# A one-core decoder layer: first attention's exponentials kept in f32, multiplied in four 32-column tiles, sums passed through DRAM, output product one step later

## The diff under test

The f16 tiles are dropped. The exponentials stay in one f32 tile, and with a stationary tile of 32 columns (eight value columns and two of ones for the denominators, 22 unused) each 512 columns of them go to another quarter of the output partitions. VectorE copies the result out, SyncE stores it to DRAM in four transfers and loads it back as numerators and, repeated over the four latents, as denominators; VectorE takes the reciprocal and the product, which is the transposed context. The output product, x1, its statistics and the centered x1 move from phase 3 to phase 4, a step later, x is loaded a second time for the residual, and the maxima's way through DRAM is issued by ScalarE. The order of work in every engine's step is changed.

```diff
-                def p3_high(n, u, k):
...
-                    nc.scalar.copy(p0h[:, cols], p0[:, cols]).then_inc(s[f"p0h_{k}"], 1)
...
-                def p3_low(n, u, k):
...
-                    nc.vector.tensor_tensor(p0l[:, cols], p0[:, cols], p0h[:, cols], ALU.subtract).then_inc(s[f"p0l_{k}"], 1)
...
+                def p3_out(n, u):
...
+                    sp.wait_ge(s["pvs"], done(n, u))
+                    sp.nop(nofuse=True)
+                    for t in range(4):
+                        sp.dma_start(c_scr[u][8 * t:8 * t + 8].rearrange("h r q -> r h q"),
+                                     pvs[u][32 * t:32 * t + CROWS, :].rearrange("r (h q) -> r h q", h=8)).then_inc(c_out[u], 16)
+                def p3_in(n, u):
+                    sp.wait_ge(c_out[u], nth(n, 4))
...
+                    sp.dma_start(num[:],
+                                 c_scr[u][:, 0:2 * LAT, :].rearrange("h (j b) q -> h j (b q)", b=2)).then_inc(c_in[u], 16)
+                    sp.dma_start(den[:], c_scr[u][:, 2 * LAT:CROWS, :].rearrange("h b q -> h (b q)").unsqueeze(1)
+                                 .broadcast_to([H, LAT, P])).then_inc(c_in[u], 16)
...
+                def p3_sums(n, u):
+                    dve.wait_ge(s["pv0"], done(n, u))
...
+                    nc.vector.tensor_copy(pvs[u][:], M[1][:]).then_inc(s["pvs"], 1)
...
+                def p3_ctx(n, u):
+                    dve.wait_ge(c_in[u], nth(n, 2))
+                    nc.vector.reciprocal(rden0[:], den[:]).then_inc(s["rden0"], 1)
...
+                    nc.vector.tensor_tensor(ctxT[:], num[:], rden0[:], ALU.mult).then_inc(s["ctxT"], 1)
...
                 if n[1] is not None:
                     p1_qc(n[1], 1 - r)
+                if n[4] is not None:
+                    p4_x1(n[4], r)
+                if n[0] is not None:
+                    p0_norm(n[0], r)
                 if n[2] is not None:
                     p2_max(n[2], r, 0)
...
                 if n[3] is not None:
+                    p3_sums(n[3], 1 - r)
                 if n[5] is not None:
                     p5_stats(n[5], 1 - r)
+                if n[4] is not None:
+                    p4_max(n[4], r)
+                if n[4] is not None:
+                    p4_rmat(n[4], r)
...
+                if n[1] is not None:
                     p2_max(n[1], 1 - r, 1)
+                if n[3] is not None:
+                    p3_ctx(n[3], 1 - r)
+                if n[4] is not None:
+                    p4_values(n[4], r)
                 if n[4] is not None:
                     p4_x2(n[4], r)
...
                 def p2_scores(n, u, k):
...
+                    if k == 0 and has(n, u, 1):
+                        pe.wait_ge(s["e0_0"], done(n, u, 1))
...
+                def p3_values(n, u):
...
+                    pe.wait_ge(s["cbd"], done(n, u))
+                    pe.wait_ge(s["e0_1"], done(n, u))
+                    pe.wait_ge(s["e0_0"], done(n, u))
+                    for t in (2, 3, 0, 1):
+                        ins = mm(M[1][32 * t:32 * t + 32, :], cbd[u][:], p0[:, 512 * t:512 * t + 512], start=True, stop=True)
+                    ins.then_inc(s["pv0"], 1)
```

More of the change, by code:

```diff
@@ L25 @@
 BF16 = mybir.dt.bfloat16
-F16 = mybir.dt.float16
 ALU = mybir.AluOpType
@@ L43 @@
 KALL = KROWS + NPART
-LN_TOP = 15 * 0.6931471805599453
+CROWS = 2 * (LAT + 1)
 WIDE = 2 * 512
@@ L126, in decoder @@
         ctile = two("ctile", [P, 2, S], BF16)
-        cbd = two("cbd", [P, NPART, 2, LAT + 1], BF16)
+        cbd = two("cbd", [P, 32])
         cst = two("cst", [P, P], BF16)
@@ L134, in decoder @@
         p0 = sb("p0", [P, H * S])
[L135 to L140, removed]
+        pvs = two("pvs", [P, 512])
+        zero = sb("zero", [P, 1])
+        num = sb("num", [P, P])
+        den = sb("den", [P, P])
+        rden0 = sb("rden0", [P, P])
         ctxT = sb("ctxT", [P, P])
@@ L168, in decoder @@
         q_scr = [nc.dram_tensor(f"q_scr{u}", (2 * NPART, P, S), BF16, kind="Internal").ap() for u in range(2)]
+        c_scr = [nc.dram_tensor(f"c_scr{u}", (H, CROWS, S), F32, kind="Internal").ap() for u in range(2)]
         m_scr = [nc.dram_tensor(f"m_scr{u}", (2 * NPART * HP, P), BF16, kind="Internal").ap() for u in range(2)]
@@ L178, in decoder @@
         st1 mv1 ve1 rs1 xn xT xnT x0b qc_ps qc qh qr qm ql cbd ctile qT qpart cstT cst
-        a0_0 a0_1 mx0_0 mx0_1 mh0 mr0 mm0 ml0 mT0 mx0T b0_0 b0_1 e0_0 e0_1 p0h_0 p0h_1 p0l_0 p0l_1 p0l_pool
-        pv5 pv0 rden0 ctxn ctxTa ctxTb ctx_lo ctx_hi
-        o x1 st2 mv2 ve2 rs2 nmean2 x1c gv g v xa mx1 nmx1 ex_0 ex_1 pT e1 rmat skip pv1 rden1 pvn x2T
+        a0_0 a0_1 mx0_0 mx0_1 mh0 mr0 mm0 ml0 mT0 mx0T b0_0 b0_1 e0_0 e0_1
+        pv0 pvs rden0 ctxT
+        o x1 st2 mv2 ve2 rs2 nmean2 x1c gv g v xa mx1 nmx1 ex_0 ex_1 pT_0 pT_1 e1_0 e1_1 rmat skip pv1 rden1 pvn x2T
         x2 st3 mv3 ve3 rs3 x2s ffn x2b y ffn_half y_half"""
@@ L184, in decoder @@
         ld_x = [sem(f"s_xin{u}") for u in range(2)]
+        ld_r = [sem(f"s_xres{u}") for u in range(2)]
         ld_c = [sem(f"s_cin{u}") for u in range(2)]
@@ L187, in decoder @@
         q_in = [sem(f"s_qin{u}") for u in range(2)]
+        c_out = [sem(f"s_cout{u}") for u in range(2)]
+        c_in = [sem(f"s_cback{u}") for u in range(2)]
         m_out = [sem(f"s_mout{u}") for u in range(2)]
@@ L262, in p0_load, with p2_load @@
                     sp.nop(nofuse=True)
-                    sp.wait_ge(s["x0b"], done(n, u, 2))
-                    sp.nop(nofuse=True)
                     sp.dma_start(xin[u][:], x_d[bass.ds((n * 2 + u) * P, P), :]).then_inc(ld_x[u], 16)
[L267 to L279, removed]
+                def p2_load(n, u):
+                    if has(n, u, 2):
+                        sp.wait_ge(s["x1"], done(n, u, 2))
+                        sp.nop(nofuse=True)
+                    sp.dma_start(x0b[u][:], x_d[bass.ds((n * 2 + u) * P, P), :]).then_inc(ld_r[u], 16)
                 def p1_out(n, u):
                     if has(n, u, 2):
-                        sp.wait_ge(q_in[u], nth(n - 1, 6))
+                        sp.wait_ge(q_in[u], nth(n - 1, 2))
                         sp.nop(nofuse=True)
@@ L299, in p1_in @@
                         rows = q_scr[u][NPART * b:NPART * (b + 1)].rearrange("a (j h) q -> (a j) (h q)", j=LAT)
-                        for part in range(NPART):
-                            r0 = 64 * b + part * NPART * LAT
-                            sp.dma_start(qst[u][r0:r0 + NPART * LAT, :], rows).then_inc(q_in[u], 16)
+                        sp.dma_start(qst[u][64 * b:64 * b + KROWS, :],
+                                     rows.unsqueeze(1).broadcast_to([NPART * LAT, NPART, H * S])).then_inc(q_in[u], 16)
+                def p3_out(n, u):
+                    if has(n, u, 2):
+                        sp.wait_ge(c_in[u], nth(n - 1, 2))
+                        sp.nop(nofuse=True)
+                    sp.wait_ge(s["pvs"], done(n, u))
+                    sp.nop(nofuse=True)
+                    for t in range(4):
[3 more added lines that the diff above has]
+                    sp.wait_ge(c_out[u], nth(n, 4))
+                    sp.nop(nofuse=True)
+                    if has(n, u, 1):
+                        sp.wait_ge(s["ctxT"], done(n, u, 1))
+                        sp.nop(nofuse=True)
+                    sp.dma_start(num[:],
+                                 c_scr[u][:, 0:2 * LAT, :].rearrange("h (j b) q -> h j (b q)", b=2)).then_inc(c_in[u], 16)
+                    sp.dma_start(den[:], c_scr[u][:, 2 * LAT:CROWS, :].rearrange("h b q -> h (b q)").unsqueeze(1)
+                                 .broadcast_to([H, LAT, P])).then_inc(c_in[u], 16)
                 def p5_store(n, u):
@@ L319, in step @@
                     p0_load(n[0], r)
+                if n[2] is not None:
+                    p2_load(n[2], r)
                 if n[1] is not None:
                     p1_out(n[1], 1 - r)
-                if n[2] is not None:
-                    p2_out(n[2], r)
+                if n[3] is not None:
+                    p3_out(n[3], 1 - r)
                 if n[1] is not None:
                     p1_in(n[1], 1 - r)
-                if n[2] is not None:
-                    p2_in(n[2], r)
+                if n[3] is not None:
+                    p3_in(n[3], 1 - r)
                 if n[5] is not None and last(n[5], 1 - r):
@@ L421, in p1_values @@
                         pool.wait_ge(s["pv0"], done(n, u, 2))
-                    for b in range(2):
-                        ins = nc.gpsimd.tensor_tensor(cbd[u][:, :, b, 0:LAT], qcp[:, :, P:P + LAT], half5[:, :, b, :], ALU.mult)
-                    ins.then_inc(s["cbd"], 1)
+                    nc.gpsimd.tensor_tensor(cbd[u][:, 0:2 * LAT].rearrange("p (j b) -> p j b", b=2),
+                                            qc[:, P:P + LAT].unsqueeze(2).broadcast_to([P, LAT, 2]), half2[:], ALU.mult)\
+                        .then_inc(s["cbd"], 1)
                 def p2_split(n, u):
@@ L492, in step @@
```

(144 more changed lines are left out.)

166 lines of the change are left out of this document (50 added, 116 removed).

## The computation

```python
C_q = x @ Wq_d + bq_d                                   # 12 latents
C_kv = x @ Wkv_d + bkv_d                                # 4 latents
q = (C_q @ W_qk + b_qk).reshape(b, s, 32, 4)
scores = einsum('bqhd,bkd->bhqk', q, C_kv) / sqrt(4)
attn = softmax(scores, axis=-1)
V = (C_kv @ Wv_u + bv_u).reshape(b, s, 32, 16)
out = einsum('bhqk,bkhd->bqhd', attn, V).reshape(b, s, 512) @ Wo + bo
...
x = x + attn_ref(layernorm(x), ...)
x = x + xattn_ref(layernorm(x), ctx_1024, ...)
x = x + ffn_ref(layernorm(x), ...)
```

## The kernel as it stood

| what | value |
|---|---|
| median of three runs | 327.04 us |
| profiled execution: time, span | 328.44 us, 326.7 us |
| busy TensorE, VectorE, ScalarE, GpSimd | 280.2, 217.9, 181.8, 171.7 us |
| ScalarE f16 cast p0h, 128x1024 (L616) | 32 times, mean 1048 ns |
| VectorE residue p0l (L811) | 32 times, mean 956 ns |
| TensorE values of the first attention (L1104) | 256 matmuls, 18.5 us busy |
| chain of waits by engine | POOL 22%, PE 16%, DVE 14%, issue 14%, ACT 6% |

### Its profile

How to read it: one execution, slowest core, us unless ns; L and a number is a source line. 1 busy time by engine, 2 the same in 40 slices (tenths; PEclk the granted TensorE clock), 3 DMA queues, 4 the chain that set the end, 5 groups by cost and what they waited for, 6 DMA issues and landing times.

```text
span 326.7 us, 8512 instructions
## 1 busy us (share of the span) xinstructions
PE 280.2 (86%) x2901; PEld 187.8 (57%) x2901; DVE 217.9 (67%) x404; ACT 181.8 (56%) x401; POOL 171.7 (53%) x374
## 2 busy tenths in 40 slices
PE   4597676878899999999999999999999999898785
PEld 3454454646566666566656665666566656555554
DVE  5304144458758787878787878787878786766633
ACT  2220245363838585858585848484848484937340
POOL 5303425362737575757575757575757575625122
PEclk9999599589979999999999999999999999999999
DMA  5850302110212222122222222222222212010000
GB/s 133 206 180 8 108 12 55 37 43 21 63 67 52 76 55 77 52 76 55 75 52 74 52 74 52 74 52 76 52 74 52 74 21 77 13 43 3 32 34 32
DMA packets 31404, 20.17 MB, mean 62 GB/s; under 512 B 22429, under 2 KB 24750, under 8 KB 31378
## 3 DMA queue, kind: packets, MB, share of 16 engines
q1 hardware_dynamic: 28770, 18.25, 20.1%
q10 hardware_dynamic: 2608, 1.58, 1.6%
HBM read 13.67 MB, written 6.16 MB: 61 GB/s over the span
## 4 chain that ended last, share of the span: by engine, by line
POOL 22%; PE 16%; DVE 14%; issue 14%; ACT 6%; DMA 1%; POOLq 1%; ACTq 1%; DVEq 0%; SPq 0%
POOL p0l L447 6%; PE bank L1130 4%; ACT p L609 3%; DVE st L821 3%; DVE x L819 3%; DVE pv L795 3%; POOL nmx L464 2%; PE bank L1012 2%; PE bank L1120 2%; PE bank L1203 2%; PE bank L1104 2%; PE wide L1162 2%; POOL rs L381 2%; POOL qcp L407 2%; POOL qr L403 2%
## 5 line engine op out<-in xcount | busy, mean ns | idle before, releaser
L1203 PE MATMUL bank<-weff,x2T 128*128 128x512 f32 x120 | 60.5, 622 | 0.8 <-ACT x2s L668 0.8
L785 DVE TENSOR_REDUCE mx<-wide 128x16 f32<-128x1024 f32 x32 | 39.2, 1224 | 18.4 <-PE wide L1051 18.0
L379 POOL TENSOR_TENSOR ve<-mv,epsc 128x1 f32<-128x1 f32 x32 | 6.0, 189 | 66.1 <-DVE mv L826 66.1
L609 ACT ACTIVATE p<-wide,lntop 128x1024 f32<-128x1024 f32 x32 | 35.8, 1120 | 3.3 <-PE wide L1082 3.2
L643 ACT ACTIVATE ex<-wide,nmx 128x128 f32<-128x128 f32 x128 | 34.7, 381 | 5.3 <-POOL nmx L464 5.2
L653 ACT ACTIVATE x1c<-x,nmean 128x512 f32<-128x512 f32 x16 | 11.6, 722 | 40.7 <-POOL nmean L457 40.7
L616 ACT CAST p0h<-p 128x1024 f16<-128x1024 f32 x32 | 33.5, 1048 | 0.2
L811 DVE TENSOR_TENSOR p0l<-p,p0h 128x1024 f16<-128x1024 f32 (+1 forms) x32 | 29.7, 956 | 4.3 <-ACT p0h L616 4.3
L395 POOL TENSOR_TENSOR x0b<-xin,cvec 128x512 f32<-128x512 f32 x16 | 20.5, 1280 | 13.8 <-DVE cvec L739 13.8
L1104 PEld LDWEIGHTS bank<-cbd,p0h 128*128 128x128 f16 x256 | 15.0, 96 | 22.1 <-POOL p0l L447 10.5
L1203 PEld LDWEIGHTS bank<-weff,x2T 128*128 128x128 f32 x120 | 19.7, 191 | 13.6 <-issue 12.3
(11 more groups left out here) (151 smaller groups left out, 662.2 us busy)
## 6 DMA issues: line engine op xcount, KB each, us to landing
qst<-q_scr SPq DMA_DIRECT2D x96, 48.0 KB
out_y<-y SPq DMA_DIRECT2D x15, 256.0 KB, 2.1
xin<-in_x SPq DMA_DIRECT2D x14, 256.0 KB, 2.7
q_scr<-qpart SPq DMA_DIRECT2D x16, 96.0 KB, 2.0
wo<-in_L_attn_Wo SPq DMA_DIRECT2D x1, 1024.0 KB, 6.8
fw<-in_L_ffn_W SPq DMA_DIRECT2D x1, 1024.0 KB
cin<-in_ctx ACTq DMA_DIRECT2D x16, 64.0 KB, 2.1
xin<-in_x ACTq DMA_DIRECT2D x2, 256.0 KB, 2.9
```

The lines of the kernel that those rows point to most:

```text
L609: nc.scalar.activation(p0[:, cols], W[k][:], ACT.Exp, bias=lntop[:], scale=float(LAT) ** -0.5).then_inc(s[f"e0_{k}"], 1)
L785: nc.vector.tensor_reduce(mx0[u][:, :, half], W[k][:].rearrange("p (b h c) -> p b h c", b=2, c=S), AX_X, ALU.max)\
L1203: ins = mm(M[3][:, 0:D], x2T[u][:, c, :], weff[:, c], start=(c == 0), stop=(c == DC - 1))
```

## Timing with the edit

Run time went up by 8.6%.

The changed kernel takes 355.01 us (median of four runs, 353.67 to 355.52), 1.086 times the kernel before (95% interval 1.0812 to 1.0907). The forecast was 343 us, between 325 and 358.

A forecast was written before the change was run, and what follows sets the result against it. No engine is full; a loop through engines working in fixed orders sets the step, 17.7 us against 16.38. Some 1.2 to 1.3 us more in about 13 steps is 16 us, giving 343 us, between 325 and 358.

The forecast's parts named there:

- the new loop: Steady step's loop through the orders of VectorE, ScalarE and TensorE: 17.7 us, against 16.38 us before.
- the way through DRAM covered: Beside the loop in a step: the way through DRAM takes some 7 us and is just covered.
- the four tiles: TensorE's values in the loop: four f32 matmuls of 512 columns, overlapping about twofold, put at 2.0 us.
- the parts of VectorE and ScalarE: In the loop: VectorE's maxima 1.2, reciprocal 1.0, product 0.3, attention end 1.8, qc 0.3; ScalarE's qcp 0.3, exponentials 1.12, x2s 0.7.
- The sum: Loop's terms on VectorE, ScalarE and TensorE, given as 17.7 us a step against 16.38 us.
- 13 steps: Pipeline's steps: some 1.2 to 1.3 us more in each of about 13, 16 us in all.
- The reciprocal: VectorE's part of the loop: grows from 32 to 128 elements, an estimated 1.0 us from 0.35.
- The way to the other side: Rival: tiles all at once in 1.0 us, reciprocal hidden behind TensorE; step about 15.6 us, kernel near 317; faster 0.21.

## Afterwards

### Why the prediction was right in direction and where its sum was wrong

**The main cause.** The sums of the first attention go through DRAM in every step, on the loop that sets the step. With this way left out the kernel took 328.3 to 335.3 us in four runs (median 334.5) instead of 355.0 us, so it accounts for 20 to 27 of the 28 us. In the middle of the kernel, counting only steps at full clock, a step took 17.56 us with it and 16.25 us without, against 16.27 us in the kernel before. It acts in two places that replace each other. As the change is written, SyncE's stores of the sums wait for the values and stand ahead of the loads of the query rows, which also pass through DRAM and which TensorE needs for the scores of the maxima. So those land late, and TensorE waits 1.39 us for them in the step looked at, 4.7 us in the first step with values and 17.2 us in all. With the loads put ahead that wait is gone, VectorE waits for the denominators instead (13.3 us in all, against 3.8 us as the change is written), and the kernel took 346.3 us.

**Slower was right, but not for the forecast's reason.** The forecast held that the new loop through the engines' orders is longer by itself, 17.7 us a step, with the way through DRAM covered. With that way left out the loop took 16.25 us, not longer than before. So the direction came from a term that the forecast put at nothing, and that the mean step measured 17.8 us is luck. In the step at full clock looked at, 17.75 us, the four tiles took 1.0 us less than forecast and the parts of VectorE and ScalarE together some 0.6 us less, and the wait of 1.39 us, which the forecast did not have, came on top. The sum has a slip besides: its terms add up to 17.84 us, and the 1.46 us that this is above 16.38 would make 19 us in 13 steps, not 16.

**The term of the four tiles was too large.** They were put at 2.0 us, twofold overlap; at full clock the four took 1.07 us, as long as a single matmul of 512 columns (1.13 us with its pipeline end). The Trainium skill says in "TensorEngine Tiling (Array Packing)", section Key Properties, that different tiles can load weights and multiply in parallel; the trace agrees, and fully so for f32 in four column tiles.

**The step that failed: "the way through DRAM takes some 7 us beside it and is just covered".** The 7 us were given without a working, and were about right: with the query loads first the way took from the end of the values near 160.9 to the start of the reciprocal at 169.75, nearly 9 us, of which the stores waited 1.45 us behind the query loads. What failed was "covered". The denominators did come in time in nearly all steps of the change as written, but the forecast took the way as one latency in parallel to TensorE, and did not ask what else one issuing engine has to send after it. SyncE issued in its order and stopped at each wait, so the query loads took over the lateness of the sums: loads that wait for a store issued at 164.58, of a kind that takes 2.1 us to land, were issued at 169.64. The Trainium skill's "DMA: Bandwidth & Descriptors", section Anatomy of one DMA — SWDGE (gpsimd) path, which is on DMAs issued from GpSimd, says that any wait on a semaphore happens on the issuing sequencer before dispatch; the trace agrees for SyncE.

**The reciprocal was sized right and lay where it was put.** An estimate of 1.0 us for 128 elements stood against 0.94 us measured. With 32 elements, 0.35 us, the kernel took 336.2 to 345.5 us instead of 355.0 us; with the query loads first it went from 346.3 to 336.7 us. Of a step at full clock that is 0.4 to 0.55 us, somewhat less than the 0.6 us by which the reciprocal is shorter; the rest of the differences lies in the steps at a lower clock, the start and the end.

**The start was left out.** The forecast multiplied 1.2 to 1.3 us by 13 steps, 16 us. With both traces cut at the additions that end the query projection, one for each pair, the middle steps gave 1.36 us in eleven, 14.9 us, close to that. But 9.0 us were lost before the fifth pair's addition, where the pipeline is filling and TensorE has little else: it stood 4.7 us for the late loads, and its mean granted clock from 43.74 to 91.45 us was 0.71, against 0.86 in that part of the kernel before. Another 3.0 us came at the end. These 12 us are what lies between 343 and 355. With the way through DRAM left out, 5.7 of the 9.0 us and all of the 3.0 us were gone.

**The way to the other side was real.** Faster was said to need four tiles at once in 1.0 us and a reciprocal that hides, with a step of 15.6 us and 317 us in all. The tiles were so; the reciprocal does not hide. With it shortened and the way through DRAM left out, most steps at full clock took 15.6 us and the kernel 322.5 us, 0.981 of the time before (0.972 to 0.990). What kept the change from it is the way through DRAM, which this rival did not name. Not settled is what sets the granted clock: without the way through DRAM three of eleven steps took some 18.1 us at a mean clock of 0.91 instead of 16.2 us, 5.7 us in all, the four runs differ by 7 us among themselves, and no run held the clock fixed.

### What to carry to other kernels

A round trip through DRAM costs more than its own latency: ask what its issuing engine has to send next, because a store that waits for late data holds back every load behind it, and if both lie on the same loop, swapping the two moves part of the wait instead of ending it (8.7 of some 20 us gained here). When the steps of a pipeline overlap, add up the loop through all engines' orders, and size the filling of the pipeline apart, since a wait there has no other work to hide it and TensorE can run at its lower clock afterwards (a granted clock of 0.50 until 72 us after a stand from 57 to 61.67 us here). Work taken off three engines (21 to 39 us each here) buys nothing where a wait for a transfer ends the step.

### What the runs showed of the hardware that was not expected

Four f32 matmuls of 512 columns in four 32-column tiles took together the time of one: 1.07 us for eight records at full clock. In a stretch with a mean granted clock of 0.52 the same eight took 1.93 us. This is the windows row of the step with that stretch in the kernel after, behind one at full clock:

```profile
160.92:178.67 17.75, 14.98 (x145) 9.29 (x144) 11.68 (x23) 8.37 (x21) 8.17 (x20) 1.00 0.34 86
...
196.58:215.83 19.25, 16.60 (x145) 9.35 (x144) 11.69 (x22) 8.36 (x21) 8.17 (x20) 0.91 0.29 78
```

The step at the lower mean clock took 1.5 us more, with the other engines' busy time unchanged. The time of VectorE's reciprocal grows with the elements in each partition: 0.35 us for 32 in the kernel before and 0.94 us for 128 in this one.
